# Two graph layers on one core: pairs of tiles in the first edge loop, experts computed beside the node finish and the second edge loop, their gated sum in a tail

## The chip, the cores and the metric

The kernel runs on one NeuronCore of a Trainium2 chip. The metric is the device time in microseconds (us) of one execution, as the median over runs of the same program.

## The reference

12,500 nodes have 256 features (`FEAT`, 4 heads of 64). Everything is float32.

```
h  = layernorm(x)
# graph layer 1 (GATv2), 200000 edges sorted by target, and one self edge per node
s      = x_l[src] + x_r[dst] + edge_attr @ W_e.T        # x_l, x_r: projections of h
alpha  = sum over 64 of leaky_relu(s, 0.2) * att         # per head
w      = exp(alpha - max over the edges of dst)
out1   = sum w * x_l[src] / sum w + bias ; x1 = x + h + silu(out1)
# graph layer 2 (GAT) on z = layernorm(x1): 131072 edges, 4 heads of 4 values each
scores = mean over heads of layernorm(gat(z)) ; the best 2 of 4 experts, softmax of the two = g
out    = x1 + sum over e of g[e] * (gelu(z @ W1[e] + b1[e]) @ W2[e] + b2[e])   # hidden width 512
```

## The kernel before

The nodes lie in 98 blocks of 128 (`BLOCKS`). The edges are sorted on the chip into tiles of 128 that hold targets of one block only; a table in DRAM (`records`) holds them, and `block_of` holds each tile's block number, which is read into registers. Four tiles are a group (`GROUP`). Each engine has an instruction stream of its own, written out by hand with semaphores; nothing is scheduled by a planner. The stages follow each other:

1. Sorting and node projections: VectorE ranks the edges, POOL scatters their records, PE projects the nodes (`vector_nodes`, `tensor_nodes`, `scalar_nodes`).
2. The first graph's loop, 415 groups, eight to a turn of the loop (`UNROLL`). POOL gathers the source rows (`tab`), SP loads the targets' rows (`trow`). For each tile VectorE makes a one-hot matrix (`onehots`), PE transposes it; `sums` adds on PE the target row, the edge's attribute product and, by the identity, the source row. ScalarE and VectorE form the leaky ReLU, VectorE multiplies by `att` and reduces to scores (`weigh`, `total`), and splits each score in a bf16 high and low part (`split`). `masked` puts a penalty and both parts in PSUM on PE; `tile_max` (VectorE) takes the maxima; `maximum` and `falls` update the running maxima, `edge_max` (PE) spreads them to the edges, `shift` and an exponential give the weights, ScalarE weighs the rows (`weights`), `aggregate` (PE) sums them, and `accumulate` (VectorE) rescales and adds. In one body for group t each engine treats t, t-1 (aggregate) and t+2 (sums).
3. The node finish over 49 pairs of blocks (`vector_finish`, `scalar_finish`, `tensor_finish`): the self edge, the division, silu, the second layernorm; POOL computes the power -0.5; z is kept transposed (`zT`).
4. The second graph's loop, 281 groups, the same functions with narrow rows (`is1` false).
5. The gates (`vector_gates`), and then the experts over 49 pairs of blocks (`tensor_experts`): for each of four experts `hidden` (eight products of 256 columns), four gelus on ScalarE, `output` (eight products), and a gated addition on VectorE.

## Time and profile before

| | us |
|---|---|
| median of 3 runs | 13627.66 (13627.63 to 13641.02) |
| the profiled execution, its own time | 13638.96 |
| its span, first to last instruction | 13637.0 |

Of the span PE is busy 74%, VectorE (DVE) 70%, POOL 42%, ScalarE (ACT) 28%; the granted clock of PE is 0.849 of full speed in the mean. Products overlap, so a row's duration is longer than its step to the next start; steps are read from the start times. PEclk is the granted clock: 1.00 is 2.4 GHz and 0.50 is 1.2 GHz.

### The profile page before, as it was taken

To read this page: it belongs to the slowest core of one execution; us is meant where nothing else is said; L and a number is where in the kernel's file an instruction comes from. 1 tells how busy PE (TensorE), PEld (TensorE's weight loads), DVE (VectorE), ACT (ScalarE), POOL (GpSimd) and SP (SyncE) were. 2 spreads that over 40 slices of the span, in tenths; PEclk is the share of its full clock that TensorE was granted. 3 is DMA by queue.
4 is the path that set the end of the run, shared out by engine and by line. 5 is a ranking of instruction groups with operands and counts; after the bars stand their busy time and mean duration, and the time that the engine had idled before them with its cause. 6 is when DMAs were issued, how large, how long until landed. Compare 5 with 4: busy or idle time off the path is not lost. (4 is left out here: it accounts for less than half of the span.)

```text
span 13637.0 us, 247593 instructions
## 1 busy us (share of the span) xinstructions
PE 10071.2 (74%) x63175; PEld 8364.0 (61%) x63175; DVE 9595.1 (70%) x33927; ACT 3810.9 (28%) x12095; POOL 5704.9 (42%) x5781
## 2 busy tenths in 40 slices
PE   0000266089999999999999985359999999979999
PEld 0000022078888888888888874247777777768887
DVE  7788777088888888888888887866666666631111
ACT  0000011044555455554545542111111111112222
POOL 0477777746666666663333320013333333310000
PEclk9999866599999999999999996556666666679999
DMA  1011133123333333333333332230000000100000
GB/s 64 7 12 12 32 79 77 19 79 82 84 85 85 85 81 85 84 84 83 84 82 83 84 78 66 73 35 7 7 6 6 7 7 6 7 24 17 17 17 15
DMA packets 1057632, 662.93 MB, mean 49 GB/s; under 512 B 627178, under 2 KB 997859, under 8 KB 1056416
## 3 DMA queue, kind: packets, MB, share of 16 engines
q1 hardware_dynamic: 787182, 328.27, 9.6%
q0 software_dynamic: 203136, 264.19, 9.4%
q10 hardware_dynamic: 66610, 64.40, 1.5%
q14 instruction: 667, 5.46, 0.1%
q8 instruction: 37, 0.61, 0.0%
HBM read 556.92 MB, written 99.34 MB: 48 GB/s over the span
## 5 line engine op out<-in xcount | busy, mean ns | idle before, releaser
L801 POOL DMA_INDIRECT wide<-xl_table,rec x1660 | 1673.4, 1008 | 2496.1 <-PE bank L884 1963.1
L1053 DVE TENSOR_REDUCE tmax<-bank 128x4 f32<-128x512 f32 x2784 | 1888.7, 690 | 792.2 <-PE bank L860 661.0
L860 PE MATMUL bank<-ident_b,score_lo 128*128 128x128 bf16 x11136 | 1931.0, 252 | 0.0
L860 PE MATMUL bank<-ident_b,score_hi 128*128 128x128 bf16 x11136 | 1925.1, 252 | 0.0
L801 POOL DMA_INDIRECT wide<-gate_table,rec x1124 | 1145.9, 1019 | 1843.5 <-PE bank L880 1480.5
L533 POOL DMA_INDIRECT records<-staged_rec,staged_slot x1563 | 1681.9, 1076 | 504.8 <-issue 463.7
L839 PE MATMUL bank<-wide 128*128 128x256 f32 (+1 forms) x5568 | 1459.0, 353 | 374.2 <-DMA wide<-xl_table,rec 301.9
L951 ACT ACTIVATE wide<-wide,weight 128x65 f32<-128x65 f32 x6640 | 1685.1, 341 | 13.4
L880 PE MATMUL bank<-wide 128*128 128x260 f32 (+1 forms) x5568 | 1527.5, 369 | 136.4 <-DVE wide L1048 73.2
L1069 DVE SCALAR_TENSOR_TENSOR arena<-arena,rescale,bank 128x65 f32 x6640 | 1427.8, 275 | 252.1 <-issue 213.2
L860 PEld LDWEIGHTS bank<-ident_b,score_lo 128*128 128x128 bf16 x11136 | 1290.9, 116 | 469.8 <-issue 247.6
L855 PE MATMUL bank<-pen,ident_b 128*128 128x512 bf16 x2784 | 1264.8, 454 | 43.9 <-DVE tmax L1053 43.9
L860 PEld LDWEIGHTS bank<-ident_b,score_hi 128*128 128x128 bf16 x11136 | 1269.3, 114 | 6.4
L839 PEld LDWEIGHTS bank<-wide 128*128 128x128 f32 x5568 | 924.7, 205 | 479.0 <-issue 289.5
L597 POOL DMA_INDIRECT records<-staged_rec,staged_slot x1024 | 1025.8, 1002 | 334.0 <-issue 305.9
L465 PE MATMUL bank<-arena,ones 128*128 128x98 f32 x4 | 1.5, 469 | 1575.0 <-DVE arena L392 1575.0
L880 PEld LDWEIGHTS bank<-wide 128*128 128x128 f32 x5568 | 919.6, 208 | 277.3 <-DVE wide L1048 149.6
L842 PE MATMUL bank<-we_sb,attrT 76*128 76x256 f32 x3320 | 998.9, 382 | 0.0
L844 PE MATMUL bank<-wide,ident 128*128 128x256 f32 x3320 | 995.8, 381 | 0.0
L465 PEld LDWEIGHTS bank<-arena,ones 128*128 128x128 f32 x4 | 1.0, 310 | 1575.5 <-DVE arena L392 1329.9
L821 PE MATMUL bank<-ident,wide 128*128 128x128 f32 x2784 | 540.6, 329 | 558.8 <-DVE wide L989 421.0
L871 PEld LDWEIGHTS bank<-new_max,wide 128*128 128x128 f32 x5568 | 929.9, 244 | 24.4 <-DVE fall L1088 1.5
(224 smaller groups left out, 18298.6 us busy)
## 6 DMA issues: line engine op xcount, KB each, us to landing
wide<-xr_table SPq DMA_DIRECT2D x1660, 128.0 KB
records<-staged_rec,staged_slot POOLq DMA_INDIRECT x2587
wide<-xl_table,rec POOLq DMA_INDIRECT x1660
wide<-adst_table SPq DMA_DIRECT2D x1124, 2.0 KB
wide<-gate_table,rec POOLq DMA_INDIRECT x1124
records<-wide SPq DMA_DIRECT2D x4, 3942.5 KB, 24.5
rec<-records SPq DMA_DIRECT2D x415, 38.0 KB
xl_table<-wide ACTq DMA_DIRECT2D x49, 260.0 KB, 2.7
```

The costliest lines, as they stand in the source:

```text
L533: nc.gpsimd.indirect_dma_start(out=out_rows, out_offset=bass.IndirectOffsetOnAxis(ap=staged_slot[0:r, o, j:j + 1], axis=0), in_=staged_rec ...
L597: nc.gpsimd.indirect_dma_start(out=out_rows, out_offset=bass.IndirectOffsetOnAxis(ap=staged_slot[:, 0, j:j + 1], axis=0), in_=staged_rec2[ ...
L801: nc.gpsimd.indirect_dma_start(out=tab[:, o, j * g.width:(j + 1) * g.width], out_offset=None, in_=gathered[g], in_offset=bass.IndirectOffs ...
L839: last = nc.tensor.matmul(dst, ohT[:, o, j, :], trow[:, t.half, j * width:(j + 1) * width], start=True, stop=not is1)
L842: nc.tensor.matmul(dst, attrT[:, o, :], we_sb[:, j, :], start=False, stop=False)
L844: last = nc.tensor.matmul(dst, ident[:, :], row, start=False, stop=True)
L855: nc.tensor.matmul(bank[:, :].rearrange("p (h e) -> p h e", h=HEADS), ident_b[:, :], pj.unsqueeze(1).broadcast_to([P, HEADS, P]), start=Tr ...
L860: last = nc.tensor.matmul(bank[:, h * P:(h + 1) * P], half[:, t.half, c:c + 1].broadcast_to([P, P]), ident_b[:, :], start=False, stop=(h = ...
L880: last = nc.tensor.matmul(AGG[j % 2][:, 0:g.sums], oh[:, o, j, :], tab[:, o, j * g.width:j * g.width + g.sums], start=True, stop=True)
L951: last = nc.scalar.activation(row, row, ACT.Copy, scale=weight[:, j * HEADS + h:j * HEADS + h + 1])
L1053: nc.vector.tensor_reduce(tmax[:, j, :], MASKED[j % 2][:, :].rearrange("p (h e) -> p h e", h=HEADS), AX.X, ALU.max).then_inc(s.m_read, 1)
L1069: nc.vector.scalar_tensor_tensor(a[:, c], a[:, c], r, bank[:, c], ALU.mult, ALU.add)
```

## The change

**The first loop works on pairs of tiles.** Tiles are padded so that two neighbours belong to one block (`run` 2: 439 groups instead of 415). One rescale, one running maximum and one accumulation serve two tiles; target rows are loaded once a pair. The leaky ReLU becomes a linear part, folded into the projections once (`vector_fold`, a 4-column product per block and per group) and an absolute value (`size`, on ScalarE). Only the second pair's source rows are added on PE (`ROWS_ON_PE`); VectorE adds the first pair's (`add_rows`). High and low parts of the scores are transposed together on PE (`score_transpose`), copied by VectorE (`turn`), and `masked` needs one product of 32 rows per head. The second loop gets the same mask.

**Experts move.** For experts 0 and 1, `hidden`, the gelus and `output` of pair q-1 stand in the node finish of pair q; experts 2 and 3 stand in the second loop, one unit (one expert, one pair) in every second group, up to group 195. Their products are stored ungated in DRAM (`y_table`). After the gates a tail loads x1 and the four products, six pairs in flight, and VectorE forms the gated sum.

```diff
+PAIR = 2
+NODE_EXPERTS, LOOP_EXPERTS = (0, 1), (2, 3)
+ROWS_ON_PE = (1,)
```

```diff
-        tiles = (edges + BLOCKS * (P - 1)) // P
+        self.run, self.row = run, width + extra
+        tiles = (edges + BLOCKS * (run * P - 1)) // (run * P) * run
...
+            def masked(t, j):
+
+                for h in range(HEADS):
+                    c = j * HEADS + h
+                    last = nc.tensor.matmul(MASKED[j % 2][:, h * P:(h + 1) * P],
+                                            select[:, c:c + 1].broadcast_to([2 * GROUP * HEADS, P]), scoreT[:, t.half, :], start=False, stop=(h == HEADS - 1))
+                last.then_inc(s.m_psum, 1)
```

The new body of PE in the first loop, and ScalarE's:

```diff
+                wait(pe, s.scoreT, t.g + 1)
+                masked(t, 0)
+                masked(t, 1)
+                if left >= 2:
+                    transposes(t.near(2))
+                for j in (2, 3):
+                    penalty(t, j)
+                    masked(t, j)
+                if left >= 1:
+                    linear(t.near(1))
                 if not start:
-                    aggregate(t.near(-1), (0, 1))
+                    aggregate(t.near(-1), 0)
                 if left >= 2:
                     sums(t.near(2), 0)
                 if not start:
-                    aggregate(t.near(-1), (2, 3))
+                    aggregate(t.near(-1), 1)
+                edge_max(t)
                 if left >= 2:
                     sums(t.near(2), 1)
-                if is1:
-                    edge_max(t)
+                if left >= 1:
+                    score_transpose(t.near(1))
```

```diff
+                start = isinstance(t.g, int) and t.g == 0
+                if not start:
+                    exponent(t.near(-1))
+                    weigh_rows(t.near(-1), (0, 1))
+                if left >= 1:
+                    size(t.near(1), 0)
+                if left >= 2:
                     copies(t.near(2))
+                if not start:
+                    weigh_rows(t.near(-1), (2, 3))
+                if left >= 1:
+                    size(t.near(1), 1)
                 rescales(t)
```

and the last part of VectorE's:

```diff
+                n.wait()
+                falls(t)
+                if not start:
+                    scale_old(b, before_regs, 1)
+                if left >= 1:
+                    weigh(u, 1)
+                    total(u)
+                if not start:
+                    n.wait()
+                    add_new(b, before_regs, 1)
                 if left >= 3:
                     onehots(t.near(3))
+                if left >= 1:
+                    turn(u)
```

The node finish, ScalarE and then PE:

```diff
-                    mean(q + 1, 1 - o)
+                    mean(q + 1)
+                if some:
+                    gelu(q - 1, 0)
                 wait(act, layer_out, q + 1)
                 nc.scalar.activation(flat(nx[:, o, :, :]), flat(nh[:, o, :, :]), ACT.Tanh,
                                      scale=0.5).then_inc(tanh_out, 1)
                 wait(act, x1_ready, q + 1)
                 act.dma_start(pair_rows(x1_table, q), nh[:, o, :, :]).then_inc(x1_stored[o], 16)
+                if some:
+                    store(q - 1, 0)
                 wait(act, z_psum, q + 1)
...
+                if some and len(NODE_EXPERTS) > 1:
+                    gelu(q - 1, 1)
                 wait(act, zg_psum, q + 1)
...
+                if some and len(NODE_EXPERTS) > 1:
+                    store(q - 1, 1)
```

```diff
+                some = not (isinstance(q, int) and q == 0)
+                if some:
+                    hidden(q - 1, 0)
                 if rows == P:
-                    mean(q + 1, 1 - o)
+                    mean(q + 1)
+                if some:
+                    output(q - 1, 0)
                 wait(pe, z_ready, q + 1)
...
+                if some and len(NODE_EXPERTS) > 1:
+                    hidden(q - 1, 1)
                 wait(pe, z_copied, q * 2 + 2)
...
                 last.then_inc(zg_psum, 1)
...
+                if some and len(NODE_EXPERTS) > 1:
+                    output(q - 1, 1)
```

The units, and where they stand on PE and ScalarE in the second loop:

```diff
+        def unit_hidden(pe, u, q, w, into):
+
+            z = zT[:, bass.ds(q * 2, 2), :]
+            for half in range(2):
+                wait(pe, hid_ready, u * 2 + (half - 1))
+                for c in (2 * half, 2 * half + 1):
+                    for r in range(2):
+                        last = nc.tensor.matmul(
+                            into[half][:, (c % 2) * 2 * P:(c % 2 + 1) * 2 * P].rearrange("p (t n) -> p t n", t=2),
+                            w[:, r, c * P:(c + 1) * P], z[:, :, r * P:(r + 1) * P], start=(r == 0), stop=(r == 1))
+                last.then_inc(hid_psum, 1)
...
+        def unit_output(pe, u, w, into):
+
+            wait(pe, hid_ready, u * 2 + 2)
+            wait(pe, y_read, u)
+            for h in range(2):
+                for c in range(4):
+                    last = nc.tensor.matmul(into[:, h * FEAT:(h + 1) * FEAT], hid[:, c, h * P:(h + 1) * P],
+                                            w[:, c, :], start=(c == 0), stop=(c == 3))
+            last.then_inc(y_psum, 1)
...
+        def unit_gelu(act, u, e, banks2):
+
+            wait(act, y_psum, u)
+            for half in range(2):
+                wait(act, hid_psum, u * 2 + (half + 1))
+                for c in (2 * half, 2 * half + 1):
+                    last = nc.scalar.activation(hid[:, c, :], banks2[half][:, (c % 2) * 2 * P:(c % 2 + 1) * 2 * P],
+                                                ACT.Gelu, bias=b1_sb[:, e, c:c + 1])
+                last.then_inc(hid_ready, 1)
...
+        def unit_store(act, u, q, e, bank, y):
+
+            wait(act, y_psum, u + 1)
+            wait(act, y_stored, u * 16)
+            nc.scalar.copy(y.rearrange("p t f -> p (t f)"), bank[:, :]).then_inc(y_read, 1)
+            wait(act, y_read, u + 1)
+            act.dma_start(y_table[bass.ds(q * (2 * P), 2 * P), e * FEAT:(e + 1) * FEAT].rearrange(
```

```diff
+                masked(t, 0)
+                masked(t, 1)
+                if unit:
+                    unit_hidden(pe, unit[0], unit[1], w1_sb[:, unit[2], :, :], HID)
+                if not start:
+                    edge_max(t.near(-1))
+                for j in (2, 3):
+                    penalty(t, j)
+                    masked(t, j)
+                if left >= 2:
+                    transposes(t.near(2))
+                if unit:
+                    unit_output(pe, unit[0], w2_sb[LOOP_EXPERTS[unit[2]]], Y)
+                if not start:
+                    aggregate(t.near(-1))
+                if left >= 2:
+                    sums(t.near(2))
+                if left >= 1:
+                    score_transpose(t.near(1))
```

```diff
+                if done:
+                    unit_store(act, done[0], done[1], LOOP_EXPERTS[done[2]], Y, y_sb)
+                if unit:
+                    unit_gelu(act, unit[0], LOOP_EXPERTS[unit[2]], HID)
+                if not start:
+                    weights(t.near(-1))
+                if left >= 2:
+                    copies(t.near(2))
```

The loads of the tail, and VectorE's body in it (`HALF` is 3, `TAIL` 6):

```diff
+            def body(k, o, rows, left):
+                q = k * TAIL + o
+                if o % HALF == 0:
+                    wait(sp, stored[o // HALF], k * (32 * HALF))
+                sp.dma_start(out_t[o], x1_table[bass.ds(q * (2 * P), 2 * P), :].rearrange("(t p) f -> p t f", p=P)
+                             ).then_inc(tail_loaded[o // HALF], 16)
+                sp.dma_start(tail[o][:, 2 * FEAT:].rearrange("p (t n) -> p t n", t=2),
+                             y_table[bass.ds(q * (2 * P), 2 * P), :].rearrange("(t p) n -> p t n", p=P)
+                             ).then_inc(tail_loaded[o // HALF], 16)
```

```diff
+                if o % HALF == 0:
+                    v.wait_ge(tail_loaded[o // HALF], k * (32 * HALF) + 32 * min(HALF, left + 1))
+                nc.vector.tensor_tensor(out_t[o], B2[o % 2][:, :].rearrange("p (t f) -> p t f", t=2), out_t[o],
+                                        ALU.add).then_inc(b2_added, 1)
+                v.wait_ge(b2_added, q + 1)
+                for e in range(EXPERTS):
...
+                        last = nc.vector.scalar_tensor_tensor(out_t[o][:, t, :], y_t[o][:, t, e, :],
+                                                              gate_t[:, o % 2, t, e:e + 1], out_t[o][:, t, :],
+                                                              ALU.mult, ALU.add)
```

The order of the instructions shows three places. On ScalarE in the node finish, before (one pair; L1215 is the exponential for which VectorE waits, L1219 the tanh):

```order
L1215 ACTIVATE small<-small 128x2x8
L1210 COPY attrT<-bank1 18x256
L1219 ACTIVATE wide<-wide 128x512
L1222 DMA x1_table<-wide 128x2x256
L1224 COPY wide<-bank0 128x512
L1225 COPY arena<-bank0 128x2x256
L1228 COPY arena<-bank4 128x2x16
```

and after, from the same exponential (L1262) on, with L1596 the gelus, L1268 the tanh:

```order
L1262 ACT_TABLE_LOAD
L1262 ACTIVATE small<-small 128x2x8
L117 REGISTER_ALU
L1250 COPY attrT<-bank1 18x256
L117 ISA x2
L1596 ACT_TABLE_LOAD
L1596 ACTIVATE staged_rec<-bank4,b1_sb 128x256 x2
L117 REGISTER_ALU
L1596 ACTIVATE staged_rec<-bank5,b1_sb 128x256 x2
L1268 ACTIVATE wide<-wide 128x512
```

Two table loads stand now in each pair. Ahead of the exponential stand the previous pair's last gelus, the copy of Z_GAT and a store, of which the last rows are:

```order
L1596 ACTIVATE staged_rec<-bank5,b1_sb 128x256 x2
L1281 ISA
L1281 COPY arena<-bank3 128x2x16
L117 REGISTER_ALU x2
L1604 COPY wide<-bank6 128x512
L1606 ISA
L1606 DMA y_table<-wide 128x2x256
L1262 ACT_TABLE_LOAD
L1262 ACTIVATE small<-small 128x2x8
```

So the exponential now has a copy of PE's last product (bank6) in front of it. On PE, one tile's mask before (either loop):

```order
L855 MATMUL bank4<-pen,ident_b 128x512
L860 MATMUL bank4<-ident_b,score_hi 128x128
L860 MATMUL bank4<-ident_b,score_lo 128x128
L860 MATMUL bank4<-ident_b,score_hi 128x128
L860 MATMUL bank4<-ident_b,score_lo 128x128
L860 MATMUL bank4<-ident_b,score_hi 128x128
L860 MATMUL bank4<-ident_b,score_lo 128x128
L860 MATMUL bank4<-ident_b,score_hi 128x128
L860 MATMUL bank4<-ident_b,score_lo 128x128
```

and the first two tiles' masks after, with what follows them in the first loop:

```order
L921 MATMUL bank4<-pen,ident_b 128x512
L921 MATMUL bank5<-pen,ident_b 128x512
L928 MATMUL bank4<-scoreT,select 128x128 x4
L928 MATMUL bank5<-scoreT,select 128x128 x4
L881 MATMUL bank0<-ident,wide 128x128 x4
L882 MATMUL bank1<-ident,rec 76x128
L921 MATMUL bank4<-pen,ident_b 128x512
L928 MATMUL bank4<-scoreT,select 128x128 x4
```

The eight products of 128 columns per tile are four now. On PE in a group of the second loop with a unit, after (L1575 is `hidden`, L1586 `output`, L1720 edge_max, L1729 the aggregate, L1690 the sums):

```order
L1575 MATMUL bank2<-arena,wide 128x256 x4
L1575 MATMUL bank3<-arena,wide 128x256 x4
L1720 MATMUL bank1<-new_max,wide 128x4 x4
L1703 MATMUL bank4<-pen,ident_b 128x512
L1710 MATMUL bank4<-scoreT,select 128x128 x4
L1703 MATMUL bank5<-pen,ident_b 128x512
L1710 MATMUL bank5<-scoreT,select 128x128 x4
L1680 MATMUL bank0<-ident,wide 128x128 x4
L1586 MATMUL bank7<-wide,staged_rec 128x256 x8
L1729 MATMUL bank6<-wide 128x20 x4
L1690 MATMUL bank1<-wide 128x4 x4
L1697 MATMUL bank1<-ident_b,score_split 32x128
```

before, the same stretch behind the masks had the transposes, the aggregate and the sums only:

```order
L821 MATMUL bank0<-ident,wide 128x128 x4
L880 MATMUL bank6<-wide 128x20
L880 MATMUL bank7<-wide 128x20
L113 REGISTER_ALU x2
L839 MATMUL bank2<-wide 128x4 x2
L880 MATMUL bank6<-wide 128x20
L880 MATMUL bank7<-wide 128x20
L839 MATMUL bank3<-wide 128x4 x2
```

`hidden` now stands ahead of edge_max, and `output` ahead of the aggregate.

## Rows read from the trace of the kernel before

**Rows 1.** Busy time by stage: stretch, length, busy us and (instructions) of each engine, clock, DMA.

```profile
2376.00:2708.00 332.00, 0.00 (x0) 0.00 (x0) 0.00 (x0) 0.00 (x0) 249.66 (x278) 0.50 0.12 14
2740.00:8295.00 5555.00, 5102.60 (x36935) 4472.48 (x36935) 4895.25 (x18675) 2772.96 (x9546) 2703.93 (x2768) 0.98 0.31 82
8295.00:9012.00 717.00, 277.69 (x882) 184.64 (x882) 574.37 (x1374) 118.26 (x293) 33.79 (x49) 0.50 0.24 72
9066.00:12022.00 2956.00, 2714.26 (x17976) 2305.36 (x17976) 1939.39 (x9262) 426.10 (x1123) 1145.88 (x1124) 0.64 0.10 7
12090.00:12120.00 30.00, 15.37 (x57) 12.46 (x58) 1.17 (x3) 5.33 (x10) 0.00 (x0) 0.66 0.51 166
12120.00:13637.00 1517.00, 1427.32 (x6510) 1206.30 (x6509) 212.70 (x488) 384.62 (x824) 52.99 (x98) 1.00 0.05 16
```

**Rows 2.** Timeline of PE in a group of the first loop: start us, us, instruction.

```profile
5599.73 0.59 PE L839 MATMUL bank<-wide 128*128 128x256 f32 x2
5600.16 0.60 PE L842 MATMUL bank<-we_sb,attrT 76*128 76x256 f32 x2
...
5604.95 0.95 PE L871 MATMUL bank<-new_max,wide 128*128 128x4 f32 x8
5605.76 0.38 PE L855 MATMUL bank<-pen,ident_b 128*128 128x512 bf16 x1
5605.98 0.22 PE L860 MATMUL bank<-ident_b,score_hi 128*128 128x128 bf16 x1
...
5606.42 0.38 PE L855 MATMUL bank<-pen,ident_b 128*128 128x512 bf16 x1
...
5607.08 0.61 PE L821 MATMUL bank<-ident,wide 128*128 128x128 f32 x4
```

**Rows 3.** ScalarE's groups, first loop, 5000 to 6000 us: count, busy us, mean ns, idle.

```profile
L951 ACT ACTIVATE wide<-wide,weight 128x65 f32<-128x65 f32 x1208 | 306.7, 341 | 2.4
```

**Rows 4.** Waits of PE, first loop, 5000 to 7000 us: total us, times, longest.

```profile
PE bank L839 <- DMA wide<-xl_table,rec: 102.1, 133, 2.0
```

**Rows 5.** Waits of VectorE in the same stretch.

```profile
DVE shifted L994 <- issue: 65.9, 18, 4.0
```

**Rows 6.** VectorE's groups, first loop, 5000 to 6000 us.

```profile
L1069 DVE SCALAR_TENSOR_TENSOR arena<-arena,rescale,bank 128x65 f32 x1212 | 260.8, 275 | 39.2 <-issue 32.2 <-PE bank L884 1.9
L1053 DVE TENSOR_REDUCE tmax<-bank 128x4 f32<-128x512 f32 x301 | 203.0, 691 | 31.3 <-PE bank L860 30.6
```

**Rows 7.** Timeline of PE in the experts' stage.

```profile
12408.31 7.07 PE L1539 MATMUL bank<-wide 128*128 128x256 f32 x32
```

**Rows 8.** Timeline of ScalarE where the experts begin.

```profile
12107.01 1.28 ACT L1507 ACT_TABLE_LOAD   x1 [1.33 <-PE bank L1529]
12108.30 0.47 ACT L1507 ACTIVATE wide<-bank,b_sb 128x256 f32<-128x256 f32 x1
```

**Rows 9.** Timeline of VectorE over one pair of the node finish.

```profile
8796.21 0.70 DVE L1323 TENSOR_TENSOR arena<-arena,small 128x520 f32 x1 [0.26 <-ACT small L1215]
...
8800.95 0.43 DVE L1334 TENSOR_SCALAR wide<-wide 128x512 f32<-128x512 f32 x1 [0.69 <-ACT wide L1219]
...
8805.02 0.73 DVE L1347 TENSOR_SCALAR wide<-wide,mv,rstd 128x256 f32<-128x256 f32 x2 [0.80 <-POOL rstd L1272]
...
8810.54 0.70 DVE L1323 TENSOR_TENSOR arena<-arena,small 128x520 f32 x1
```

**Rows 10.** The chain of waits in the second loop: start us, us, what.

```profile
10508.05 0.85 PE bank L860 x8
10508.91 0.43 PE bank L855
...
10512.39 1.01 PE bank L839 x4
...
10517.69 1.61 PE bank L871 x8
```

**Rows 11.** Timeline of VectorE in the experts' stage.

```profile
12405.04 0.88 DVE L1579 SCALAR_TENSOR_TENSOR staged_rec<-bank,gate_t,staged_rec 128x256 f32<-128x256 f32 x2 [6.04 <-PE bank L1539]
```

1103 lines of the change are left out of this document (682 added, 421 removed).

## Prediction

> **What bounds the kernel now.** I read the busy shares by stage first, since the page's totals mix four stages with different limits [rows 1]. The first stage (sorting the edges, projecting the nodes) is left alone by every number below: the changed kernel adds a fold of about ten small VectorE operations and six 4-column products per pair of blocks, and these lie under the 332 us before 2708 us in which POOL alone still scatters records [rows 1]. The first graph's loop takes 5555 us for 415 groups, 13.4 us each, with PE busy 92% and VectorE 88%, at a granted clock of 0.98. The node finish takes 717 us for 49 pairs, 14.6 us each, at clock 0.50; VectorE is busy 80% and PE 39%, so it is one long VectorE chain. The second graph's loop takes 2956 us for 281 groups, 10.5 us each; PE is busy 92%, but at clock 0.64, mostly 1.2 GHz. The experts take 1547 us from the gates to the end, 31 us a pair, with PE busy 94% at clock 1.00 and everything else nearly idle [rows 1].
>
> Then the timelines. In the first loop the reader is to see start-to-start steps: an f32 product of 256 columns costs 0.43 us, one tile's mask 0.66 us (0.22 for the penalty, eight 128-column products of 0.055), the four small products of edge_max 0.95 us, the transposes 0.6 us [rows 2]. ScalarE's 65-column row operation is 306.7 us for 1208, 0.254 each, so two tiles' rows take 2.03 us [rows 3]. A tile of the aggregate is a 260-column product (0.44) and a small one, together 0.62. One body's PE sum is 12 x 0.43 + 4 x 0.66 + 0.95 + 0.6 + 4 x 0.62 = 11.8 us of the 13.4; waits for gathers add 102 us in 2000 us of the loop, 0.7 us a group [rows 4]. PE is the bound. VectorE has a stall of 3.7 us once in eight groups, when the loop turns (65.9 us, 18 times) [rows 5].
>
> **First loop (pairs of tiles of one block).** Padding to pairs makes 439 groups of 415 (1756 tiles for 1660). Per group PE loses two products with the identity (rows of half the tiles are added by VectorE), the low halves of the mask (16 x 0.055 = 0.9), and the four 17-column products, which ride in the aggregate (277 columns, 0.46 each). It gains one 16-column product and one transpose. New sum: 10 x 0.43 + 4 x 0.44 + 4 x 0.46 + 0.95 + 0.6 + 0.35 = 9.8 us. VectorE: four maxima 2.6, one addition of 512 columns 0.69, two multiplications 1.38, the reduction of 1024 columns 1.2, the one-hots 0.68, two rescales and two additions of 260 to 277 columns 1.8 (between the 65-column row at 0.275 and the 520-column row at 0.70), two running maxima 1.0, eight small ones 1.4: 10.7 us [rows 6, 9]. ScalarE: 16 x 0.254, sizes 1.1, copies 1.5, two exponentials 0.43: 7.1 us.
> None of these is the period, I find; the chain across engines is. From `shift`: 0.17, exponential 0.22, rows of tiles 0 and 1 2.03, size 0.5, four copies 1.5, rows of tiles 2 and 3 2.03 (6.5 us in all), then PE: second aggregate 0.92, edge_max 0.95, second sums with ROWS_ON_PE 6 x 0.43 = 2.58, score transpose and its end 0.3, the copy on VectorE 0.17: 11.4, with handovers 11.7. `turn` stands last in VectorE's body, so the next `shift` is behind it. Plus 3.6/8 for the turn of the loop: **12.15 us, x 439 = 5334, -221 us**. The bounds are the busiest engine (10.7 + 0.45: 4895 us) and today's 13.4 (5880 us); I take the chain, as each of its links has a row. The gathers are no longer in it: the half that needs them is PE's last step.
>
> **Node finish (two experts' units beside it).** A unit is 16 products of 256 columns. In the experts' stage sixteen such products (printed as x32, two passes each) take 7.07 us, the end of the last one (0.17) included, so eight take 3.45 [rows 7], and a gelu takes 0.47 us [rows 8]. So two units add 13.8 us of PE at 2.4 GHz and 27.6 at 1.2, to a pair of 14.6. The price is in the queues, as the order shows. ScalarE's exponential of the next pair is now behind the store of expert 1, which waits for PE's last product, and behind a table load of 1.28 us [rows 8]. From z_ready: transposes 0.55, hidden 3.45, the 16-column products 0.95, output 3.45 and its end 0.2 make 8.6; copy 0.58, table 1.28, exponential 0.22 make 10.75, where VectorE was ready at 5.2 (4.8 plus two more small links) [rows 9]. VectorE's next stretch (4.05) ends at 14.8. ScalarE meanwhile waits for the mean (PE has hidden in front of it: 12.4), copies 0.36, loads the gelu table 1.28, four gelus 1.65: 15.8, then the tanh: 16.45. VectorE's rest with POOL's power is 4.8 us [rows 9]: 21.3 us at 2.4 GHz. Doing the same at 1.2 GHz gives 35. PE would then be busy 33 of 35 us with long products, which in the experts' stage goes with a clock of 1.00, so the slow case does not sustain itself; I add 1.2 us for stretches that are slow after PE's waits. **22.5 us, x 49 = 1103, +390 us**, with bounds 21.3 (+331) and 35 (+1000). The first weights are waited for at the stage's start: half of the 4.2 MB that took 15 us before the experts, **+8 us**. The last pair's units lie under the gate rows and their 39 us store.
>
> **Second loop (two experts in it).** Here the chain of waits is PE at 1.2 GHz: penalty 0.43, eight mask products 0.85, edge_max 1.61 [rows 10]. A plain group loses half of the mask products, 16 x 0.107 = 1.7 us at that clock, and comes to 4 x 0.86 + 1.61 + 0.9 for the transposes + 3.75 for sums and aggregate (eight 4-column and eight 20-column rows; four take 1.01) + 0.2 = 9.9 us. VectorE is busy 6.9 us a group today (1939 of 281 groups) and gets the copy of the turned scores and more dependent steps: 8.3. With a quarter of the time fast, as now, 9.2. Units stand in every second group up to 196 of the 281. In a unit group hidden comes ahead of edge_max, on which `shift`, the exponential (now with its table load) and `weighted` wait; output comes ahead of the aggregate, on which VectorE's accumulation, one-hots and `turn` wait. So both halves of a unit are on the chain. Masks 0.9, hidden 6.0 (slow at first, fast at its end), edge_max 1.1, masks 1.0, transposes 0.5, output 3.45, aggregate 1.0: 14; VectorE's last additions, one-hots, `turn` 2.1, waits 0.4: 16.5 us. The pair of groups is 25.7; the stall of the loop's turn hides under hidden. 98 x 25.7 = 2519, and 85 plain groups at 9.5 (with the stall) = 808: **3327, +371 us**. Bounds: all at 2.4 GHz 13.1 and 8.3 (2830 us with the stalls), all at 1.2 GHz 23.5 and 9.9 (4150 us). The middle is nearer the fast bound because a unit is the same dense work that had clock 1.00.
>
> **Experts' stage becomes a tail.** Per pair of blocks VectorE does a copy 0.2, an addition 0.7 and eight operations of 256 columns, 0.88 us a pair with 0.03 between [rows 11]: 4.6 us. DMA brings 1.31 MB and takes 0.26; in the 30 us after the gates 166 GB/s kept the engines busy 0.51, so 325 GB/s at full use [rows 1] and 4.8 us. Loads go by threes into buffers that the last stores free, so neither hides all of the other: 5.2 us, x 49 + 10 = 265 against 1547: **-1282 us**. Bounds 4.6 and 8 us a pair (-1312 to -1145).
>
> **Sum**: 13637 - 221 + 390 + 8 + 371 - 1282 = 12903 us of span. The profiled execution took 13638.96, 2 us over its span, and 11.3 over the median of 13627.66; so 12894, and I say **12890 us** (-5.4%).
>
> **A rule weighed.** In the trace the table load is 1.28 us and the next gelu starts 0.01 us later [rows 8]; my sums use that.
> The Trainium skill (ScalarE: Activation LUTs, What ACT_TABLE_LOAD costs) says that each switch of sets costs a drain of about 1.38 us more, 2.66 in all. By that, as an estimate from the figure of that page, 2 x 1.38 x (49 + 98) = 406 us would be added.
>
> **Rivals.**
> (a) *A switch costs more than its own row.* The one load of the trace followed an idle engine (1.33 us) [rows 8], so it shows no drain of running work. If each of two switches a pair and a unit costs as much again as its row, 2 x 1.28 x (49 + 98) = 376 us: 13270. Chance 0.12; the row speaks for it neither way; the sentence on the Trainium skill above is this rule.
> (b) *Slower than before: the units run at 1.2 GHz.* The finish is at 0.50 and the second loop at 0.64 today. If the 4-column products between the units keep the clock there, a unit costs 13.8 us, the finish 35 us a pair (+612 over my sum) and the loop 4150 (+823): 14325. It decides once about half of the units' time is slow, +740. Against it: PE would then be nearly gapless. Chance 0.11.
> (c) *First loop gains nothing.* ScalarE's chain has no slack in my sum; one more handover of 1.2 us a group gives 13.4 x 439 = 5880, +546: 13435. Chance 0.10.
> (d) *Better than the chain.* If PE takes its last sums early, the first loop runs at 11.3 (-370), and with long fast stretches the second at 3000 (-330) : 12190; half of both 12540. Chance 0.20.
> (e) *No change*: the 1282 us won are eaten by (b) in part. 0.02.
> My forecast, 12650 to 13150: 0.45.
> A measurement of this kernel tells about 0.2% from no change. Faster: my forecast, (d), (a), (c): 0.87. Same 0.02. Slower 0.11. For 8 in 10 the range takes in (a), (c) and the nearer part of (d): 12300 to 13500.
>
> **What would show it.** First loop: 12.15 us a group, PE waiting for ScalarE's second half of rows; PE near 80% busy. Finish: 22.5 us a pair, VectorE waiting 5 us for the exponential and about 1.5 us for the tanh, clock over 0.9. Second loop: unit groups near 16.5 us, plain ones near 9.2. Tail near 5.2 us a pair. The prediction falls if the finish or the second loop shows a clock under 0.6, if the gap ahead of the exponential is more than the table's 1.28 us, or if the first loop is over 13 us a group.

## The result, and the profile after

The changed kernel takes 13388.07 us (median of 4 runs, 13373.14 to 13398.2) against 13634.34 for the kernel before: ratio 0.9819, 95% interval 0.9805 to 0.9833, so 1.8% faster. Forecast were 12890 us, 5.4%. The direction and the range held; the gain is a third of the forecast one.

Busy time by stage after, in the columns of [rows 1]: first loop, node finish, second loop with units, second loop behind the units, tail.

```profile
2734.00:8306.00 5572.00, 5157.92 (x28096) 3771.45 (x28096) 4264.99 (x11854) 2877.56 (x10537) 2730.63 (x2864) 0.93 0.26 67
8306.00:9379.00 1073.00, 918.96 (x4142) 766.79 (x4142) 591.28 (x1473) 453.21 (x868) 33.82 (x49) 0.91 0.24 74
9435.00:12100.00 2665.00, 2535.36 (x12678) 1972.96 (x12679) 1341.41 (x6422) 746.94 (x1466) 785.72 (x788) 0.69 0.10 15
12100.00:13039.00 939.00, 915.66 (x4229) 672.15 (x4227) 594.60 (x2854) 119.61 (x343) 337.61 (x336) 0.50 0.12 15
13102.00:13371.00 269.00, 130.13 (x294) 61.20 (x294) 212.73 (x491) 17.70 (x49) 52.90 (x98) 0.50 0.69 257
```

| us | before | forecast | after |
|---|---|---|---|
| first loop | 5555 | 5334 | 5572 |
| node finish | 717 | 1115 | 1073 |
| second loop | 2956 | 3327 | 3604 |
| experts, or tail | 1547 | 265 | 269 |

Two rows miss, by 238 and 277 us, and the finish gives 42 back; with the small parts between the stages that is the 468 us by which the span of 13371.5 exceeds the forecast 12903. The clock column names the suspect: 0.93 in the first loop where it was 0.98, and 0.50, which is 1.2 GHz throughout, in the 85 plain groups at the end, where the loop of before had 0.64. These groups carry fewer products than before and still take 10.8 us from start to start (905 / 84) for 10.5.

First loop, timeline of VectorE: the subtraction `shift` begins each group, so the difference of two starts is a step.

```profile
5447.24 0.17 DVE L1068 TENSOR_TENSOR shifted<-score,bank 128x16 f32<-128x16 f32 x1 [0.53 <-issue]
5458.76 0.17 DVE L1068 TENSOR_TENSOR shifted<-score,bank 128x16 f32<-128x16 f32 x1 [0.53 <-issue]
5471.79 0.17 DVE L1068 TENSOR_TENSOR shifted<-score,bank 128x16 f32<-128x16 f32 x1 [0.53 <-issue]
5486.78 0.17 DVE L1068 TENSOR_TENSOR shifted<-score,bank 128x16 f32<-128x16 f32 x1 [4.00 <-issue]
5501.83 0.17 DVE L1068 TENSOR_TENSOR shifted<-score,bank 128x16 f32<-128x16 f32 x1 [0.61 <-issue]
```

The undisturbed step is 11.52 us (the forecast chain was 11.7). The next, 13.03, holds a stretch at 1.2 GHz. At the turn of the loop two steps of 15.0 follow each other: the stall of 3.5 us, and behind it the products at 1.2 GHz. Eight steps of 11.53, 7.0 for the turn and one or two dips of 1.5 make 101 us, the measured 12.64 a group.

What bounds the step is told by PE's waits. Two rows of the whole kernel, the last figures being PE's idle time ahead of them and who ended it:

```profile
L921 PE MATMUL bank<-pen,ident_b 128*128 128x512 bf16 x1756 | 631.8, 401 | 207.2 <-DVE tmax L1113 207.2
L948 PE MATMUL bank<-wide 128*128 128x277 f32 x3512 | 1130.4, 449 | 1.7 <-ACT wide L1023 1.7
```

PE waited for ScalarE's weighted rows 1.7 us in all 439 groups, and for VectorE's maxima 0.47 us in each. Its own products fill the other 11.05 us of an undisturbed step, and it is busy 93% of the stage where the prediction had near 80%.

The mask, timeline of PE, first in the first loop at 2.4 GHz, then in a plain group of the second at 1.2 GHz. L921 and L1703 are a tile's penalty, L928 and L1710 its four products.

```profile
5605.73 0.39 PE L921 MATMUL bank<-pen,ident_b 128*128 128x512 bf16 x1 [0.47 <-DVE tmax L1113]
5606.06 0.39 PE L928 MATMUL bank<-scoreT,select 32*128 32x128 bf16 x4
5606.38 0.39 PE L921 MATMUL bank<-pen,ident_b 128*128 128x512 bf16 x1
...
12312.54 0.59 PE L1703 MATMUL bank<-pen,ident_b 128*128 128x512 bf16 x1
12313.06 0.60 PE L1710 MATMUL bank<-scoreT,select 32*128 32x128 bf16 x4
12313.60 0.60 PE L1703 MATMUL bank<-pen,ident_b 128*128 128x512 bf16 x1
```

A tile's mask takes 0.65 us from start to start, as long as with eight products of 128 rows [rows 2]; at 1.2 GHz it is 1.06 for 1.28 [rows 10]. Half of the products are gone, and nothing or half of what was counted is saved: the penalty ahead of 32-row products takes 0.32 where it took 0.22. The starts of the single products, which the rows above put together, show where the time goes. At 2.4 GHz a product of 32 rows steps 0.056 us to the next of its kind, as one of 128 rows does, but the last one steps 0.146 to the penalty behind it. So each change between products of 128 and of 32 rows costs 0.1 us, and a tile has two.

One pair of the node finish: ScalarE's store and exponential, and VectorE behind them.

```profile
8863.05 0.58 ACT L1604 COPY wide<-bank 128x512 f32<-128x512 f32 x1 [3.65 <-PE bank L1586]
8864.21 1.28 ACT L1262 ACT_TABLE_LOAD   x1 [0.57 <-ACT wide L1604]
8865.50 0.22 ACT L1262 ACTIVATE small<-small 128x16 f32<-128x16 f32 x1
8865.86 0.70 DVE L1406 TENSOR_TENSOR arena<-arena,small 128x520 f32 x1 [6.73 <-ACT small L1262]
...
8870.60 0.43 DVE L1417 TENSOR_SCALAR wide<-wide 128x512 f32<-128x512 f32 x1 [0.70 <-ACT wide L1268]
```

VectorE waits 6.7 us for the exponential, which stands behind PE's last product, the copy and the table load.

### The profile page after: what moved, and what is told of

The parts are those of the page before. It is cut to its first block and busy times, and to the rows that moved or that the text cites. A ratio compares the mean times of both kernels' runs of the same rounds, so it can differ in the third digit from the quotient of the medians.

```text
span 13371.5 us, 205927 instructions
## 1 busy us (share of the span) xinstructions
PE 10303.7 (77%) x50905; PEld 7539.7 (56%) x50905; DVE 8979.0 (67%) x27212; ACT 4326.9 (32%) x13620; POOL 5702.7 (43%) x5877
## 5 line engine op out<-in xcount | busy, mean ns | idle before, releaser
L551 POOL DMA_INDIRECT records<-staged_rec,staged_slot x1563 | 1677.6, 1073 | 504.8 <-issue 463.7
L896 PE MATMUL bank<-wide 128*128 128x256 f32 x3512 | 1190.6, 423 | 3.6 <-ACT attrT L998 1.4
L948 PE MATMUL bank<-wide 128*128 128x277 f32 x3512 | 1130.4, 449 | 1.7 <-ACT wide L1023 1.7
L898 PE MATMUL bank<-we_store,attrT 76*128 76x256 f32 x3512 | 1107.0, 398 | 0.0
L1575 PE MATMUL bank<-arena,wide 128*128 (+1 forms) x3136 | 943.9, 467 | 0.0
L1575 PEld LDWEIGHTS bank<-arena,wide 128*128 128x128 f32 x3136 | 741.8, 242 | 159.4 <-issue 19.2
L921 PE MATMUL bank<-pen,ident_b 128*128 128x512 bf16 x1756 | 631.8, 401 | 207.2 <-DVE tmax L1113 207.2
L898 PEld LDWEIGHTS bank<-we_store,attrT 76*128 76x128 f32 x3512 | 719.4, 205 | 113.2
L896 PEld LDWEIGHTS bank<-wide 128*128 128x128 f32 x3512 | 670.3, 207 | 195.3 <-ACT attrT L998 70.7
L948 PEld LDWEIGHTS bank<-wide 128*128 128x128 f32 x3512 | 700.1, 210 | 129.5 <-issue 2.5
L1710 PEld LDWEIGHTS bank<-scoreT,select 32*128 32x128 bf16 x4496 | 381.7, 125 | 549.1 <-DVE scoreT L1860 344.9
L1710 PE MATMUL bank<-scoreT,select 32*128 32x128 bf16 x4496 | 585.7, 289 | 136.3 <-DVE scoreT L1860 136.0
L448 DVE TENSOR_TENSOR_SCAN arena<-arena 128x320 f32<-128x320 f32 (+4 forms) x784 | 656.4, 879 | 50.3 <-DVE arena L444 0.2
```

The costliest lines, as they stand in the source:

```text
L551: nc.gpsimd.indirect_dma_start(out=out_rows, out_offset=bass.IndirectOffsetOnAxis(ap=staged_slot[0:r, o, j:j + 1], axis=0), in_=staged_rec ...
L896: nc.tensor.matmul(dst, ohT[:, o, j, :], trow[:, t.half, p * FEAT:(p + 1) * FEAT], start=True, stop=False)
L898: last = nc.tensor.matmul(dst, attrT[:, o, :], we_sb[:, j, :], start=False, stop=p not in ROWS_ON_PE)
L948: last = nc.tensor.matmul(AGG[p][:, 0:g.acc], oh[:, o, j, :], tab[:, o, j * g.row + HEADS:(j + 1) * g.row], start=(j % 2 == 0), stop=(j % ...
L1575: last = nc.tensor.matmul(into[half][:, (c % 2) * 2 * P:(c % 2 + 1) * 2 * P].rearrange("p (t n) -> p t n", t=2), w[:, r, c * P:(c + 1) * P ...
L1710: last = nc.tensor.matmul(MASKED[j % 2][:, h * P:(h + 1) * P], select[:, c:c + 1].broadcast_to([2 * GROUP * HEADS, P]), scoreT[:, t.half, ...
```

## The experiments

Where a text below says "the loop", it is the second loop from its first `shift` to its last: 3573 us in the changed kernel, 2936 in the kernel before.

**The old mask back in the second loop.** Per tile one penalty and eight products of 128 rows; no turned scores.

```diff
-                wait(pe, s.scoreT, t.g + 1)
+                wait(pe, s.split, t.g + 1)
...
-                                            select[:, c:c + 1].broadcast_to([2 * GROUP * HEADS, P]),
-                                            scoreT[:, t.half, :], start=False, stop=(h == HEADS - 1))
+                    for low in range(2):
+                        c = low * GROUP * HEADS + j * HEADS + h
+                        last = nc.tensor.matmul(MASKED[j % 2][:, h * P:(h + 1) * P],
+                                                score_split[:, t.half, c:c + 1].broadcast_to([P, P]), ident_b[:, :],
+                                                start=False, stop=(h == HEADS - 1 and low == 1))
...
-                    score_transpose(t.near(1))
-                    turn(u)
```

> The changed kernel, but the second loop makes its mask as the kernel before did (per tile one penalty and eight products of 128 rows; no transposed scores). Theory A (the new mask with 32 rows is what leaves PE at 1.2 GHz through the plain groups, where the granted clock of the changed kernel is 0.50 and of the kernel before 0.64): the last 85 groups go back to 10.5 us a group from 10.9, clock near 0.64, and the pair of groups with a unit from 27.35 to about 26.5; the loop gains 30 to 120 us, the kernel comes to about 13300. Theory B (the clock does not care for the mask): every group pays the work at 1.2 GHz, 11.53 for 10.59 us as the steps of both kernels at that clock show, so the loop is 250 us longer and the kernel about 13630.

12638.04 us, ratio to the kernel before 0.9287 (0.9269 to 0.9304): 750 us less than the changed kernel, six times the most that theory A allowed. Stretches with units and behind them:

```profile
9435.00:11430.00 1995.00, 1890.98 (x15550) 1666.85 (x15549) 1289.31 (x6204) 741.04 (x1456) 802.43 (x786) 0.96 0.13 20
11430.00:12285.00 855.00, 785.48 (x5563) 675.17 (x5561) 580.53 (x2780) 124.79 (x352) 327.42 (x338) 0.67 0.13 17
```

The loop takes 2826 us. The clock is 0.96 where the units stand (0.69 in the changed kernel). A unit group and a plain one, 19.6 us here, and 20.4 in the mean over all such pairs (every second unit group takes 11.4 us), where the mean was 27.2:

```profile
10399.99 0.16 DVE L1829 TENSOR_TENSOR shifted<-score,bank 128x16 f32<-128x16 f32 x1
10409.74 0.17 DVE L1829 TENSOR_TENSOR shifted<-score,bank 128x16 f32<-128x16 f32 x1 [1.26 <-PE bank L1721]
10419.58 0.16 DVE L1829 TENSOR_TENSOR shifted<-score,bank 128x16 f32<-128x16 f32 x1
```

Theory B fell. A was right in kind and far too small, as it looked at the plain groups only: units and full masks together keep PE at 2.4 GHz, and either alone does not.

**No units, with either mask.** Nothing of experts 2 and 3 is computed; the tail reads the products of experts 0 and 1 twice.

```diff
-            if not some or o not in SPOTS or (isinstance(k, int) and k < 0):
+            if True or not some or o not in SPOTS or (isinstance(k, int) and k < 0):
```

> The changed kernel with the units of experts 2 and 3 left out of the second loop (those two experts are never computed; the tail reads the products of experts 0 and 1 twice). Theory A: without units all 281 groups run like the last 85 do, at 1.2 GHz and 10.9 us, so the loop takes about 3050 us, more than the 2956 of the kernel before although it has fewer products; a unit with its group is then worth (27.35 - 21.8) = 5.6 us. Theory B (the units are what disturbs the clock): plain groups come to 9.2 to 9.9 us, the loop to 2600 to 2800.

> As the run without units (experts 2 and 3 never computed), and with the mask of the kernel before in the second loop: this is the second loop of the kernel before. Theory A: 2956 us, clock 0.64, 10.5 us a group, so about 95 us less than with the new mask. Theory B: the loop is longer with the old mask, by up to 250 us.

In a run each the loop takes 3031 us with the new mask and 2841 with the old one. Each whole loop in one row, new mask first:

```profile
9440.00:12495.00 3055.00, 2987.84 (x13760) 2188.87 (x13760) 1939.14 (x9261) 395.90 (x1123) 1128.89 (x1124) 0.50 0.09 9
```

```profile
9440.00:12308.00 2868.00, 2684.26 (x17976) 2307.34 (x17976) 1885.75 (x8979) 395.92 (x1123) 1085.24 (x1124) 0.62 0.10 10
```

Theory A holds: by itself the new mask, with 4200 fewer instructions on PE, makes the loop 190 us longer, twice what A said. With the old mask the 98 units are free (2826 against 2841 us): they pay with the clock for their own 7 us each. With the new mask they cost 542 us.

**Rows, products or the detour?** The new mask differs from the old in three things: 32 rows, four products a tile, and the turned scores. Four more kernels, of one run each, fill the scheme; the edit is that of four products of 128 rows. With ones the first memset writes 1.0; with eight products a column of `ident_b`, of 32 or 128 rows, stands for `select` and picks the high or the low part alone.

```diff
-        scoreT = sb("scoreT", [2 * GROUP * HEADS, 2, P], BF16)
+        scoreT = sb("scoreT", [P, 2, P], BF16)
-        select = sb("select", [2 * GROUP * HEADS, GROUP * HEADS], BF16)
+        select = sb("select", [P, GROUP * HEADS], BF16)
...
+            n.add(nc.vector.memset(scoreT[:, :, :], 0.0))
+            n.link(nc.vector.memset(select[:, :], 0.0))
...
-                                            select[:, c:c + 1].broadcast_to([2 * GROUP * HEADS, P]),
+                                            select[:, c:c + 1].broadcast_to([P, P]),
```

> The changed kernel, with the second loop's mask still made of four products a tile, but each over 128 rows: the turned scores and the selecting columns are filled up with zeros from 32 rows to 128. Theory A (what keeps PE at 2.4 GHz is how many rows its products fill): the second loop comes to the 2826 us that it takes with the old mask, or a little less, clock over 0.9 where units stand; the kernel to about 12640. Theory B (it is the number of products, eight in place of four, or the turned scores' own detour through VectorE): the loop stays at 3573 us, clock 0.69 and 0.50, the kernel at about 13390. Theory C (rows that hold zeros do not count): as B.

> As the run with four products of 128 rows, but the 96 rows that were zeros in the moving operand hold ones (their selecting columns are zero, so the sums are the same). Theory A (which numbers the rows hold does not matter): second loop 3212 us as there. Theory B (zeros do not count in full): nearer to 2826.

> The changed kernel, with the second loop's mask made of eight products a tile of 32 rows each (high and low part selected apart, from the same turned scores). So far the second loop took 3573 us with four products of 32 rows, 3212 with four of 128 rows (96 of them zeros), 2826 with eight of 128 rows and no turned scores. Theory A (rows decide): it stays at 3573 us or is longer, since at 1.2 GHz a 32-row product takes 0.134 us and there are 16 more a group (2.1 us): up to 4100. Theory B (the number of products decides): 2826 to 3212 us.

> The changed kernel with the second loop's mask as eight products a tile of 128 rows, but from the turned scores (96 rows of ones or zeros that the selecting columns leave out). So far the loop took 3212 us with four such products and 2826 with eight and no turned scores. Theory A (the rest of 386 us is the number of products, which keep PE full): near 2826 us, or some 50 more for the wait. Theory B (the rest is PE's wait for VectorE's copy of the turned scores, 1.2 to 2.1 us in each group of the run with four, in which it idles and behind which its clock falls): 3200 us or more.

| mask of a tile | turned scores | loop, us | clock with units |
|---|---|---|---|
| 4 products, 32 rows (changed) | yes | 3573 | 0.69 |
| 8 products, 32 rows | yes | 4038 | 0.67 |
| 4 products, 128 rows, zeros | yes | 3213 | 0.79 |
| 4 products, 128 rows, ones | yes | 3220 | 0.79 |
| 8 products, 128 rows | yes | 3499 | 0.87 |
| 8 products, 128 rows (old) | no | 2826 | 0.96 |

So the rows are worth 360 us with four products and 539 with eight, and what they hold does not matter. The mask of a tile, from the start of its penalty to the start of what follows its last product (medians), splits this:

| mask of a tile | us at 2.4 GHz | us at 1.2 GHz |
|---|---|---|
| 4 products, 32 rows | 0.65 | 1.07 |
| 4 products, 128 rows | 0.44 | 0.85 |
| 8 products, 32 rows | 0.87 | 1.50 |
| 8 products, 128 rows | 0.66 | 1.28 |

With eight products as with four, 32 rows cost 0.21 us a tile more at either clock: it is the two changes, not the products. The run with eight of 32 rows shows it, 0.96 us for eight products (0.12 each, the change back to the penalty in it):

```profile
12803.37 0.59 PE L1703 MATMUL bank<-pen,ident_b 128*128 128x512 bf16 x1
12803.89 1.03 PE L1711 MATMUL bank<-scoreT,ident_b 32*128 32x128 bf16 x8
12804.85 0.61 PE L1703 MATMUL bank<-pen,ident_b 128*128 128x512 bf16 x1
```

As an estimate from these steps, the changes themselves are 4 x 0.21 x 281 = 236 us of the 360 and of the 539; the rest goes with the clock. Whether the clock is lower for the rows or for the changes isn't shown, as every run with 32 rows has both. The products' number is no help: theory A of the last run fell, the loop with eight and turned scores takes 3499 us. The rest is the detour, by which are meant the wait for the turned scores, one product more and the first two penalties put ahead of the masks; the runs do not part these. PE's rows in that run, with the wait at the group's start, in two neighbouring groups:

```profile
10201.57 1.07 PE L1713 MATMUL bank<-scoreT,ident_b 128*128 128x128 bf16 x16 [1.08 <-DVE scoreT L1863]
...
10210.86 1.89 PE L1713 MATMUL bank<-scoreT,ident_b 128*128 128x128 bf16 x16 [2.35 <-DVE scoreT L1863]
10212.54 5.71 PE L1577 MATMUL bank<-arena,wide 128*128 x16
```

and the waits of 1700 us of the loop (total, times, longest), here and with four products of 128 rows:

```profile
PE bank L1713 <- DVE scoreT L1863: 203.5, 132, 2.5
```

```profile
PE bank L1712 <- DVE scoreT L1862: 133.0, 141, 2.2
```

In each group PE stands idle for 1.1 to 2.4 us until VectorE, whose `turn` is the last of its body, has copied the scores, and the unit's `hidden` behind it then begins at 1.2 GHz (eight products, printed as x16, in 5.7 us for 3.7). Over the whole loop PE stands idle 477 us where it does 169 with the old mask: 308 of the 673 us are idle time. The rest lies in products that take longer, at a clock of 0.87 for 0.96, and in the one product more.

With 128 rows the penalty at 1.2 GHz steps 0.38 to 0.43 us and the four products 0.43, for 0.54 and 0.53:

```profile
12110.34 0.59 PE L1705 MATMUL bank<-pen,ident_b 128*128 128x512 bf16 x1
12110.72 0.63 PE L1712 MATMUL bank<-scoreT,select 128*128 128x128 bf16 x4
12111.14 0.64 PE L1705 MATMUL bank<-pen,ident_b 128*128 128x512 bf16 x1
12111.57 0.64 PE L1712 MATMUL bank<-scoreT,select 128*128 128x128 bf16 x4
```

**The old mask in both loops.** The same edit in `tensor_gnn_loop` and `vector_gnn_loop`.

> The changed kernel with the mask of the kernel before in both loops. Second loop as in the first run: 2826 us. First loop, theory A (there too the 32-row products cost clock: 14% of the time is at 1.2 GHz, against 4% before): the dips of 1.5 us and the 3.5 us behind each turn of the loop go, and the turned scores' product and copy leave the chain (0.45 us); the step goes from 12.64 to between 11.5 and 12.0 us, the loop 280 to 500 us shorter, the kernel 12140 to 12360. Theory B (the dips belong to the waits of the chain, not to the mask): only the 0.45 us go, 200 us, 12440. Theory C (the eight products lengthen PE's part of the chain by what the low halves cost, 0.9 us): the step rises, 12700 or more.

11921.83 us, ratio 0.8760 (0.8745 to 0.8774). The first loop, and 2000 us of the second:

```profile
2734.00:7600.00 4866.00, 4736.67 (x34655) 3998.96 (x34654) 4154.52 (x11402) 2891.24 (x10515) 2823.58 (x2864) 0.99 0.30 76
8730.00:10730.00 2000.00, 1872.59 (x15545) 1652.39 (x15546) 1283.10 (x6201) 740.63 (x1456) 784.42 (x785) 0.97 0.13 20
```

Theory A, and more: the step is 11.06 us for 12.64, the loop 700 us shorter. The undisturbed step fell to about 10.65, by 0.9 and not by 0.45. PE's idle time went from 0.94 to 0.30 us a group, turns included, with its waits for VectorE's maxima down from 110 to 15 us in 3000; and the masks cost no more than before. The dips are almost gone and a turn costs about 3 us for 7.0. PE is busy 97% now and is the bound.

**Sixteen groups to a turn of the first loop**, in the changed kernel and with the old masks.

```diff
-    runs = (groups - AHEAD - UNROLL) // UNROLL
-    with engine.Fori(1, 1 + runs) as k:
-        for o in range(UNROLL):
-            body(Step(k, o), AHEAD)
+    runs = (groups - AHEAD - UNROLL) // (2 * UNROLL) * 2
+    with engine.Fori(0, runs // 2) as turn:
+        for half in range(2):
+            for o in range(UNROLL):
+                body(Step(turn * 2 + (1 + half), o), AHEAD)
```

> The changed kernel with sixteen groups to a turn of the first loop in place of eight, all else the same: 27 turns fewer. Theory A (a turn costs 7.0 us, 3.5 of stall and as much again because PE runs at 1.2 GHz for 10 us behind it: two steps of 15.0 where an undisturbed one is 11.53): 27 x 7.0 = 190 us less, kernel about 13200. Theory B (the slow stretch is not tied to the stall and comes anyway): 27 x 3.5 = 95 us less, about 13290. Theory C (a longer body costs more at each turn): no gain.

> The kernel with the old mask in both loops, and sixteen groups to a turn of the first loop. A turn costs 2.8 us here (a step of 13.4 where the others are 10.65), so 27 turns fewer give 75 us: 11845. The rival is that the longer body gives nothing: 11920.

13212.73 us (0.9703, 0.9686 to 0.9720), 175 us less than the changed kernel: near theory A (190), so the slow stretch belongs to the stall. With the old masks 11827.81 us (0.8699, 0.8684 to 0.8713), 94 us less. This is the fastest version of the study, 13.0% under the kernel before.

**The table loads, and their place.** Tanh for gelu (other numbers in the products), and the store behind the exponential.

```diff
-                                                ACT.Gelu, bias=b1_sb[:, e, c:c + 1])
+                                                ACT.Tanh, bias=b1_sb[:, e, c:c + 1])
```

```diff
                     mean(q + 1)
+                if not (isinstance(q, int) and q < 2):
+                    store(q - 2, 1)
                 if some:
                     gelu(q - 1, 0)
...
-                if some and len(NODE_EXPERTS) > 1:
-                    store(q - 1, 1)
```

> The kernel with the old mask in the second loop only, and with tanh in place of gelu in every unit, so that ScalarE switches no table (the experts' products are other numbers). Theory A (a table load costs its row of 1.28 us where it lies on a chain, nothing more): the node finish goes from 21.6 to about 19.0 us a pair, 125 us; in the second loop at most 1.28 us a unit, 0 to 125 us; the kernel 12390 to 12510. Theory B (a switch costs about twice its row): the finish loses 5 us a pair, 250 us, the kernel under 12390. Theory C (PE bounds the pair, 18 us of products at 2.4 GHz and some at 1.2): the finish stays over 20 us.

> The kernel with the old mask in the second loop only, and in the node finish ScalarE stores expert 1's product of a pair behind the next pair's exponential and mean, not ahead of them. Theory A (VectorE's 6.7 us wait for that exponential is the store's wait for PE's last product): the wait falls to about 1.5 us, the pair from 21.6 to 18.5 or 19.5 us where PE's 18 us bound it: 100 to 150 us less, 12490 to 12540. Theory B (the store stands now ahead of the next unit's gelus and makes those and PE late by as much): no change, 12640.

Without switches: 12584.95 us in one run, a pair of the finish 20.47 us for 21.63, the second loop unchanged (2833 us for 2826). Two loads of 1.28 on VectorE's chain give 1.16 us back, some 55 us in all: theory C, as PE's products take the place.

```profile
8861.46 0.59 ACT L1604 COPY wide<-bank 128x512 f32<-128x512 f32 x1 [3.72 <-PE bank L1586]
8863.03 0.22 ACT L1262 ACTIVATE small<-small 128x16 f32<-128x16 f32 x1 [0.98 <-ACT wide L1604]
```

From the end of the copy to the exponential: 0.98 us without the load, 1.87 with it. A switch costs less than its row here, since part of it lies in the time in which the store is issued. The Trainium skill (ScalarE: Activation LUTs, What ACT_TABLE_LOAD costs) has a drain of 1.38 us on top of each; this trace doesn't show it in either place.

The moved store: 12678.78 us (0.9320, 0.9304 to 0.9336) against 0.9287: a little slower. VectorE's waits in the finish, 8400 to 9300 us, moved store, then the changed kernel:

```profile
DVE wide L1418 <- ACT wide L1270: 255.1, 40, 6.4
DVE arena L1407 <- ACT small L1262: 95.3, 40, 3.0
```

```profile
DVE arena L1406 <- ACT small L1262: 291.2, 42, 7.2
```

The wait for the exponential fell to 2.4 us and came back as 6.4 us for the tanh, behind the store and four gelus; the pair takes 22.75 us. Theory B.

**Three experts in the loop; all rows on VectorE.**

```diff
-NODE_EXPERTS, LOOP_EXPERTS = (0, 1), (2, 3)
+NODE_EXPERTS, LOOP_EXPERTS = (0,), (1, 2, 3)
```

```diff
-ROWS_ON_PE = (1,)
+ROWS_ON_PE = ()
```

> The kernel with the old mask in both loops, and with experts 1, 2 and 3 in the second loop and expert 0 alone in the node finish. Theory A (with PE at 2.4 GHz a unit costs the loop little, since 98 units made it 2826 us against 2841 without them): 49 units more cost up to 3.8 us each, 190 us, and the finish, now with one unit, falls from 21.6 to 16 or 17 us a pair, 250 us less: 11800 to 11900. Theory B (the slots were free only up to PE's idle time; now PE is full): a unit costs its 7 us, 340 us, so 12000.

> The kernel with the old mask in both loops and sixteen groups to a turn, and all source rows of the first loop added by VectorE (none by PE). PE is busy 97% there and VectorE 85%. Theory A (PE bounds the step of 10.85 us): two products of 0.43 us fewer a group; VectorE does 0.69 us more, 10.1 us in all, so the step comes to 10.2 to 10.4 us, 200 to 280 us less, 11550 to 11630. Theory B (the chain over ScalarE's size and VectorE's total gets longer by the addition): the step stays or rises, 11828 or more.

Three experts: 12100.06 us (0.8898, 0.8883 to 0.8913), 178 us slower than with two. The finish, with the clock down at 0.73, gives 114 us back; the loop takes 3052 us, 4.9 us for each further unit. Neither theory's total: the finish won half of what A said. All rows on VectorE: 11947.08 us (0.8765, 0.8743 to 0.8787), 119 us slower than the fastest version. PE's busy share went from 98.5% to 93.8% and the undisturbed step stayed at 10.7 us: theory B. PE now waits for VectorE's maxima and split scores, so behind PE a chain over VectorE stands at the same length. The 119 us are 85 in the first loop, where the step at a turn takes about 14.8 us for 13.8, and 39 in the second, whose code is the same; why these grew is open.

```profile
2734.00:7604.00 4870.00, 4569.58 (x32917) 3585.52 (x32917) 4317.35 (x11852) 2928.76 (x10522) 2848.92 (x2864) 0.99 0.31 77
```

## Why the prediction was right or wrong

- **What bounds the stages**: held. The part on the clock named the finish and the second loop as slow, but asked only what units would meet there, not what the edit to the mask would do.
- **First loop, 12.15 us a group**: the undisturbed step came out (11.7 forecast, 11.53 measured), but not by the forecast path, so this was luck. The chain over ScalarE's rows does not hold PE up (1.7 us in all); PE bounds the step itself, with 11.05 us of products where the sum had 9.8, and 0.47 us of waiting for VectorE. The failed terms are PE's sum and "plus 3.6/8 for the turn of the loop". A turn costs 7.0 us, since PE runs at 1.2 GHz behind the stall, and one or two dips of 1.5 us come on top: 0.5 us a group, 220 of the 238 us. The old mask takes the dips and most of the turn's price away, so they are the mask's. PE's sum saved 0.9 us of low halves; the mask with 32 rows saved none of it (0.65 us a tile for 0.66), and that is most of the 1.25 us by which it was short.
- **Node finish, 22.5 us a pair**: 21.6, at a clock of 0.91. The queue argument came out in the total (21.3 at 2.4 GHz) and in kind, with VectorE waiting for the exponential behind PE's last product; its two waits were 6.7 and 0.7 us where about 5 and 1.5 stood. The 1.2 us added for slow stretches was mostly not needed.
- **Second loop, 3327 us**: the step that failed. "A plain group ... 9.2", with "a quarter of the time fast, as now", took 10.8 us in the mean with no fast time at all behind the units and 11.5 between them; the unit group itself took 15.7 (forecast 16.5). (A quarter of the time at 8.3 and the rest at 9.9 is 9.5 and not 9.2, so the sum was also low by its own terms.) Two causes, both in the mask: a tile costs 1.07 us at 1.2 GHz where the sum had 0.86 (0.8 us a group), and the new mask with its wait in front goes with a lower clock. The miss is 2668 - 2519 = 149 us in the 98 pairs of groups, 905 - 808 = 97 in the plain ones, and 31 at the loop's ends.
- **Tail, 5.2 us a pair**: 269 us for 265, 5.3 a pair when the same 10 us are taken off.
- **The rule weighed**, and rival (a): fell: with no switches a pair of the finish is 1.16 us shorter and the second loop no shorter, so the load's row is its whole cost or less here. Rival (b), units at 1.2 GHz, came true in part in the loop (62% of the time at 1.2 GHz with units) and not in the finish (0.91). Rival (c), "first loop gains nothing", came out in its words (5572 us for 5555) by another mechanism than ScalarE's handover; its price of 13.4 x 439 = 5880 us is not nothing but a loss, and was not reached. The sizes of rival (d) are passed with the old masks: 2826 us for the second loop and 11.06 us a group in the first. Of the signs named, "PE near 80% busy" and "PE waiting for ScalarE's second half of rows" were missed (93%, and no such wait).

What stays open: how the detour lowers the clock, since 365 of the 673 us between eight full products with and without turned scores are not idle time; and whether rows or changes of rows go with the lower clock.

## What to carry to other kernels

Where PE changes between its two clocks, as it does here, count an edit to its products twice: what it takes off, and what it does to the clock of all the work around it. Work taken off PE can cost more than it saves when it leaves products of few rows between full ones and a small wait behind; here the mask with half the products cost 1466 us in two loops (13388.07 to 11921.83), six times what the whole change had won. In this kernel dense work was cheapest beside other dense work: 98 units of 7 us were free beside full masks (2826 us with them, 2841 without) and cost 542 us beside the new ones.

## What the runs showed of the hardware

- A bf16 product of 128 columns steps 0.107 us to the next of its kind at 1.2 GHz and 0.056 at 2.4, over 32 rows as over 128. The change between the two kinds is what costs: a 512-column penalty steps 0.54 and 0.32 us to a 32-row product for 0.43 and 0.22 to a 128-row one, and the last 32-row product 0.24 and 0.146 to the penalty. That is 0.21 us a tile, with four products or eight.
- PE's granted clock with units was 0.69 where the mask's products span 32 rows and 0.79 where they span 128. The numbers in the added rows made no difference: zeros and ones gave 3213 and 3220 us, at 0.79 both.
- PE busy is not PE fast: without units and with the new mask it was busy 98% of 3055 us and at 1.2 GHz throughout.
